# Attention scores with the row maximum among the contraction rows

## The diff under test

Keys are staged as four parts of 16 a head (high, high, low, ones) and turned in 64 rows a head, two heads to a tile `kp`. Queries are turned as low, high, and eight DMAs spread them to `qp`, where each head has the rows low, high, high; the rows 48 and 49 of a head take the negated maximum's high and low part, now float32, by four DMAs (`maximum_rows`, two on SP's queue, two on ACT's). Each score product then has everything in its contraction rows, so the selecting products and the second key product go. The order on PE changes too: the maxima are turned ahead of the output product, and `heads(0)` runs ahead of `scores(0)`; on ACT `copy_k(0)` comes before the first exponentials.

```diff
         st_q = sb("at_st_q", [P, NT, NH, 2, HS])
-        st_ka = sb("at_st_ka", [P, NT, NH, 2, HS])
-        st_kb = sb("at_st_kb", [P, NT, NH, 2, HS])
+        st_k = sb("at_st_k", [P, NT, NH, 4, HS])
         qc = sb("at_qc", [P, NG, SEQ], F32R)
-        ka = [sb(f"at_ka{i}", [P, NG, SEQ], F32R) for i in range(2)]
-        kb = [sb(f"at_kb{i}", [P, NG, SEQ], F32R) for i in range(2)]
-        qm = [sb(f"at_qm{i}", [P, NG, 4, SEQ], F32R) for i in range(2)]
+        kp = [sb(f"at_kp{i}", [P, PAIRS, SEQ], F32R) for i in range(2)]
+        qp = [sb(f"at_qp{i}", [P, PAIRS, 2, SEQ], F32R) for i in range(2)]
         km = sb("at_km", [P, NG, 4, SEQ], F32R)
         cm = sb("at_cm", [P, NT, NH])
-        cb = sb("at_cb", [P, NT, 2, NH], BF16)
-        cz = sb("at_cz", [P, SEQ], BF16)
+        cb = sb("at_cb", [P, NT, 2, NH])
+        cz = sb("at_cz", [2 * NH, SEQ], F32R)
...
+        def maximum_rows(eng, par, e):
+
+            for c in range(2):
+                eng.dma_start(qp[par][bass.ds(64 * e + MAX_ROW + c, 1), :, e, :].bitcast(F32),
+                              cz[NH * c + e:NH * c + NH:2].bitcast(F32)).then_inc(max_in, 16)
+
         def stage_low(eng, f, t):
 
             eng.wait_ge(st_hi, 4 * f + 2 * t + 2)
...
-            eng.tensor_tensor(st_q[:, t, :, 1, :].bitcast(F32R), m1[:, t, 0:NH, :], st_q[:, t, :, 0, :],
+            eng.tensor_tensor(st_q[:, t, :, 0, :].bitcast(F32R), m1[:, t, 0:NH, :], st_q[:, t, :, 1, :],
                               ALU.subtract).then_inc(st_lo[t], 1)
-            eng.tensor_tensor(st_kb[:, t, :, 0, :].bitcast(F32R), m1[:, t, NH:, :], st_ka[:, t, :, 0, :],
+            eng.tensor_tensor(st_k[:, t, :, 2, :].bitcast(F32R), m1[:, t, NH:, :], st_k[:, t, :, 0, :],
...
+                if back:
+                    sp.wait_ge(cz_a, b + 1)
+                    maximum_rows(sp, par, 0)
                 if not front:
                     return
                 f, new = b + 1, 1 - par
-                for copied, count, out, src, landed in ((hd_k, 4, km, ka[new], km_in), (hd_q, 2, qm[new], qc, qm_in)):
-                    sp.wait_ge(copied, count * f + count)
-                    if isinstance(b, int) and copied is hd_q:
-                        sp.wait_ge(masks, f + 2)
-                    for j in range(4):
-                        rows = slice(32 * j, 32 * j + 32)
-                        sp.dma_start(out[rows, :, j, :].bitcast(F32), src[rows].bitcast(F32)).then_inc(landed, 16)
+                keys = kp[new][:].rearrange("p (n i) s -> p n i s", i=2)
+                sp.wait_ge(hd_k, 4 * f + 4)
+                for j in range(4):
+                    sp.dma_start(km[bass.ds(32 * j, 32), :, j, :].bitcast(F32),
+                                 keys[bass.ds(64 * (j % 2), 32), :, j // 2].bitcast(F32)).then_inc(km_in, 16)
+                if isinstance(b, int):
+                    sp.wait_ge(masks, f + 2)
+                queries = qp[new][:].rearrange("p (n i) e s -> p n i e s", i=2)
+                sp.wait_ge(hd_q, 2 * f + 2)
+                for j in range(4):
+                    row, i, e = 64 * (j % 2), j // 2, j % 2
+                    sp.dma_start(queries[bass.ds(row, 2 * HS), :, i, e].bitcast(F32),
+                                 qc[bass.ds(32 * j, 2 * HS)].bitcast(F32)).then_inc(qm_in, 16)
+                    sp.dma_start(queries[bass.ds(row + 2 * HS, HS), :, i, e].bitcast(F32),
+                                 qc[bass.ds(32 * j + HS, HS)].bitcast(F32)).then_inc(qm_in, 16)
...
-            g.memset(cz[:], 0.0).then_inc(prep, 1)
-            g.memset(st_kb[:, :, :, 1, :], 0.0).then_inc(prep, 1)
+            g.memset(st_k[:, :, :, 3, :], 1.0).then_inc(prep, 1)
...
-                    act.copy(st_q[:, t, :, 0, :].bitcast(F32R), q).then_inc(st_hi, 1)
-                    act.copy(st_ka[:, t].bitcast(F32R), k.unsqueeze(2).to_broadcast([P, NH, 2, HS])).then_inc(st_hi, 1)
+                    act.copy(st_q[:, t, :, 1, :].bitcast(F32R), q).then_inc(st_hi, 1)
+                    act.copy(st_k[:, t, :, 0:2, :].bitcast(F32R),
+                             k.unsqueeze(2).to_broadcast([P, NH, 2, HS])).then_inc(st_hi, 1)
 
                 def copy_k(t):
-                    for i, dst in ((1, ka[new]), (2, kb[new])):
-                        act.wait_ge(hd_ps, 6 * f + 3 * t + i + 1)
-                        act.copy(dst[:, :, t * P:(t + 1) * P],
-                                 ps[:, WORK + i].rearrange("p (g t) -> p g t", g=NG)).then_inc(hd_k, 1)
+                    for i in range(2):
+                        act.wait_ge(hd_ps, 6 * f + 3 * t + i + 2)
+                        act.copy(kp[new][:, 4 * i:4 * i + 4, t * P:(t + 1) * P],
+                                 ps[:, WORK + 2 - i].rearrange("p (g t) -> p g t", g=4)).then_inc(hd_k, 1)
...
-                    act.copy(cz[0:32, :], ps[0:32, PV_BANK, 0:P].bitcast(BF16)).then_inc(cz_a, 1)
+                    act.copy(cz[:], ps[0:2 * NH, PV_BANK, 0:SEQ]).then_inc(cz_a, 1)
+                    act.wait_ge(cz_a, b + 1)
+                    maximum_rows(act, par, 1)
+                if front:
+                    copy_k(0)
+                if back:
                     exponentials(0)
                 if front:
-                    copy_k(0)
                     stage(1)
                 if back:
                     exponentials(1)
...
-                    v.tensor_scalar(cb[:, :, 0, :], cm[:], -1.0, None, ALU.mult).then_inc(cb_v, 1)
+                    v.tensor_scalar(cb[:, :, 0, :].bitcast(F32R), cm[:], -1.0, None, ALU.mult).then_inc(cb_v, 1)
                     v.wait_ge(cb_v, 2 * b + 1)
-                    v.scalar_tensor_tensor(out=cb[:, :, 1, :], in0=cm[:], scalar=-1.0, in1=cb[:, :, 0, :],
-                                           op0=ALU.mult, op1=ALU.subtract).then_inc(cb_v, 1)
+                    v.scalar_tensor_tensor(out=cb[:, :, 1, :].bitcast(F32R), in0=cm[:], scalar=-1.0,
+                                           in1=cb[:, :, 0, :], op0=ALU.mult, op1=ALU.subtract).then_inc(cb_v, 1)
...
-                    for i, st in enumerate((st_q, st_ka, st_kb)):
+                    for i, (st, bank) in enumerate(((st_q, 0), (st_k, 2), (st_k, 1))):
                         if t == 0:
                             if i == 0:
                                 pe.wait_ge(v_v, NT * f + 2)
                             elif i == 1:
+                                pe.wait_ge(qk_v, NT * f + 2)
+                            else:
                                 wait_reuse(pe, o_v, z + 1)
-                            else:
-                                pe.wait_ge(qk_v, NT * f + 2)
                         elif i == 0:
                             pe.wait_ge(hd_q, 2 * f + 1)
                         else:
                             pe.wait_ge(hd_k, 4 * f + i)
-                        for n in range(NG):
-                            last = pe.transpose(ps[:, WORK + i, n * P:(n + 1) * P],
-                                                st[:, t, 4 * n:4 * n + 4].rearrange("p h c d -> p (h c d)"), idn[:])
+                        wide = 4 if i == 0 else 2
+                        for n in range(4):
+                            h = wide * (4 * max(i - 1, 0) + n)
+                            last = pe.transpose(ps[:, WORK + bank, n * P:(n + 1) * P],
+                                                st[:, t, h:h + wide].rearrange("p h c d -> p (h c d)"), idn[:])
                         last.then_inc(hd_ps, 1)
...
-                        keys = slice(0, P) if c < 2 else slice(P, SEQ)
-                        x = qm[par][:, n, 2 * c:2 * c + 2, :] if c < 2 else qm[par][:, n, :, P:SEQ]
-                        heads_ = (2 * c, 2 * c + 1) if c < 2 else range(4)
-                        width = SEQ if c < 2 else P
-                        for i, j in enumerate(heads_):
-                            pe.matmul(out[:, i * width:(i + 1) * width], selb[:, 4 * n + j, :],
-                                      cz[:, SEQ - width:SEQ], start=i == 0, stop=False, skip_group_check=True)
-                        pe.matmul(out, ka[par][:, n, keys], x, start=False, stop=False, skip_group_check=True)
-                        pe.matmul(out, kb[par][:, n, keys], x, start=False, stop=True,
-                                  skip_group_check=True).then_inc(sc_ps, 1)
+                        if c < 2:
+                            last = pe.matmul(out, kp[par][:, 2 * n + c, 0:P], qp[par][:, 2 * n + c],
+                                             start=True, stop=True)
+                        else:
+                            for i in range(2):
+                                last = pe.matmul(out[:, i * SEQ:(i + 1) * SEQ], kp[par][:, 2 * n + i, P:SEQ],
+                                                 qp[par][:, 2 * n + i, :, P:SEQ], start=True, stop=True)
+                        last.then_inc(sc_ps, 1)
...
+                    maxima(3)
                 if tail:
...
-                    maxima(3)
                 if front:
                     qkv(1)
```

(50 more changed lines are left out.)

## The program it belongs to

```python
h = s4d(...)                                   # [8, 256, 256] float32
q, k, v = split(layernorm(h) @ W_attn.T + b_attn)
q, k = rope(q), rope(k)                        # 16 heads of 16
scores = einsum('bhqd,bhkd->bhqk', q, k) / 4
w = softmax(where(causal, scores, -inf))
h = h + einsum('bhqk,bhkd->bhqd', w, v) @ W_o.T + b_o
h = h + experts(layernorm(h))
```

## The kernel as it stood

| | before |
|---|---|
| time, median of 3 runs | 675.44 us (671.81 to 676.75) |
| profiled execution, its own time | 677.73 us |
| its span | 675.9 us |
| PE busy | 478.2 us |
| DVE busy | 466.9 us |
| ACT busy | 252.2 us |
| POOL busy | 275.9 us |

### One profiled run, no edit

The page is one execution under the profiler, slowest core; times in us unless marked ns, Lnnn a source line. Parts: engine busy times, 40 slices in busy tenths (PEclk is TensorE's granted clock), DMA queues, the critical chain, the costliest instruction groups (busy, mean ns, idle before and its releaser), DMA issues. The chain is left out here.

```text
span 675.9 us, 12317 instructions
## 1 busy us (share of the span) xinstructions
PE 478.2 (71%) x3998; PEld 365.0 (54%) x3999; DVE 466.9 (69%) x897; ACT 252.2 (37%) x475; POOL 275.9 (41%) x310
## 2 busy tenths in 40 slices
PE   0014334428899999999998747769838999999910
PEld 0014334325576766667675436547626888888810
DVE  7999975868295866959566147885745777777717
ACT  0212225021525536264463416436733444444300
POOL 0099992463543525345351220321014555555310
PEclk9999568678899999999999958779878999999975
DMA  6200001110202021020211043027441222222119
GB/s 156 73 0 2 0 0 37 38 44 19 63 1 63 1 63 40 23 62 0 62 24 39 0 133 125 1 77 265 129 167 55 77 75 75 77 78 78 54 53 343
DMA packets 29354, 45.17 MB, mean 67 GB/s; under 512 B 4816, under 2 KB 20944, under 8 KB 28816
## 3 DMA queue, kind: packets, MB, share of 16 engines
q1 hardware_dynamic: 22688, 26.23, 14.2%
q0 software_dynamic: 4464, 14.42, 6.3%
q10 hardware_dynamic: 2176, 4.19, 1.7%
HBM read 27.14 MB, written 9.31 MB: 54 GB/s over the span
## 5 line engine op out<-in xcount | busy, mean ns | idle before, releaser
L750 DVE TENSOR_REDUCE at_cm<-at_ps 128x2 f32<-128x512 f32 (+1 forms) x96 | 60.3, 683 | 51.1 <-PE at_ps L929 50.4
L411 PE MATMUL s_ps<-s_a_re,s_zc 128*32 128x64 f32 x512 | 26.2, 304 | 77.9 <-DVE s_a_re L306 60.0
L640 POOL TENSOR_SCALAR_AFFINE_SELECT at_pt<-at_pt 128x512 f32<-128x512 f32 x64 | 42.7, 678 | 61.0 <-ACT at_pt L678 58.8
L678 ACT ACTIVATE at_pt<-at_ps 128x512 f32<-128x512 f32 x96 | 56.0, 601 | 19.6 <-PE at_ps L955 17.2
L1696 POOL DMA_INDIRECT ex_xin<-x_scratch,fetch_i x39 | 37.8, 969 | 57.3 <-SPq L1607 37.3
L411 PEld LDWEIGHTS s_ps<-s_a_re,s_zc 128*32 128x32 f32 x512 | 18.2, 167 | 79.0 <-issue 79.0
L1747 PE MATMUL ex_ps<-w_all,ex_h_hi 128*128 x156 | 59.3, 414 | 0.4 <-issue 0.4
L1702 POOL DMA_INDIRECT y_scratch<-ex_y,place_i x39 | 38.4, 985 | 50.3 <-DVE ex_y L1825 50.3
L623 POOL TENSOR_TENSOR at_m<-at_qk,at_rope 128x256 f32<-128x256 f32 x32 | 33.8, 1076 | 61.1 <-DVE at_qk L758 61.1
L1730 PE MATMUL ex_ps<-w_all,ex_x_hi 128*128 x156 | 49.7, 400 | 1.2 <-DVE ex_x_lo L1800 0.8
L1783 ACT CAST ex_h_hi<-ex_ps 128x512 fp32r<-128x512 f32 x39 | 22.9, 587 | 73.0 <-PE ex_ps L1737 73.0
(11 more groups left out here) (275 smaller groups left out, 1428.1 us busy)
## 6 DMA issues: line engine op xcount, KB each, us to landing
ro_wst<-in_rw SPq DMA_DIRECT2D x16, 512.0 KB, 3.7
at_km<-at_ka SPq DMA_DIRECT2D x32, 128.0 KB, 2.6
at_qm<-at_qc SPq DMA_DIRECT2D x32, 128.0 KB, 2.5
co_y<-y_scratch ACTq DMA_DIRECT2D x8, 512.0 KB, 7.1
x_scratch<-shared_place POOLq DMA_DIRECT2D x4, 512.0 KB, 3.0
shared_place<-in_b_all POOLq DMA_DIRECT2D x1, 2048.0 KB, 7.6
out<-h_all SPq DMA_DIRECT2D x8, 256.0 KB, 5.5
s_c_re<-in_x_t SPq DMA_DIRECT2D x2, 512.0 KB, 7.5
```

What stands on the lines that cost most here:

```text
L411: last = pe.matmul(ps[half][32 * j:32 * j + 32, 64 * q:64 * q + 64], zc[half][:, 4 * q + j, :], a[half][:, 4 * q + j].rearrange("p b l -> ...
L640: g.affine_select(out=d, in_=d, compare_op=ALU.is_ge, fill=0.0, base=0, pattern=[[0, 4], [1, P]], channel_multiplier=-1).then_inc(msk_g, 1)
L678: act.activation(pt[n % 2][:, c * 512:(c + 1) * 512], ps[:, SCORE + u % 4, :], ACT.Exp, scale=1.0 / math.sqrt(HS)).then_inc(ex_a, 1)
L750: v.tensor_reduce(dst, ps[:, SCORE + u % 4].rearrange("p (h k) -> p h k", h=4 if c == 0 else 2), AX_X, ALU.max).then_inc(mx_v, 1)
```

## Forecast, written ahead of the run

DVE was to bound the maxima half, unchanged at 13.05 us, and ACT the rest, falling from 15.7 to about 13.5 us. Roughly 2.2 us a batch over 8 batches gave 17 us, hence 659 us, between 646 and 675.

## Measured

The edit cost 1.2% of the run time.

| | before | after |
|---|---|---|
| time, median of 4 runs | 675.04 us | 682.64 us (681.27 to 684.14) |
| ratio, with 95% interval | | 1.0125 (1.0091 to 1.016) |
| profiled execution, its own time and span | 677.73, 675.9 us | 684.14, 682.4 us |
| PE busy | 478.2 us | 446.2 us |
| DVE / ACT / POOL busy | 466.9 / 252.2 / 275.9 us | 466.9 / 243.4 / 272.1 us |

What follows compares the result with a forecast made beforehand.

Steps and rivals of the forecast that it cites:

- What PE gives back: Scores of a group of four heads: 2.24 us becomes about 0.8 us, 5.8 us a batch, little of it on the path.
- What bounds the score half next: Rest of a batch: ACT becomes the limit, 9 to 10 us behind about 4; 15.7 falls to about 13.5 us.
- The hop: New DMA of the maxima into the contraction rows: 2.52 us to land, partly covered by output product and head transposes.
- The maxima half: The batch's half with the maxima: DVE works without a gap for 13.05 us, and all of that work stays.
- The clock: Addition to the slower side: a clock that falls as PE works less; no size given.
- The strongest other side: Hop well over 2.52 us, PE idle at negated maxima, bubbles per group: half 16.2 us, kernel 680; over 1% slower 0.08.

## Afterwards

### Why the prediction was wrong

The forecast was 659 us, and the kernel took 682.6. Main cause, stated outright: the new order of the work costs more than the shorter products give. With the DMAs of the maxima left out and the order of before, the shorter products took 664.2 us, about 9 less than the kernel before in the same set of runs (673.3). The same kernel in the changed order took 679.3 us, so the order costs 15.0 us. The maxima's DMAs add some 3 us more (682.6 against 679.3, from two sets of runs, intervals that overlap). In ratios to the kernel before that is 1.4% off, 2.2% on and 0.5% on. The three are differences along one row of kernels, so it is no test of them that they add up to the measured 1.25%. The DMAs in the order of before were never run, so what they would cost without other work ahead of the first scores is open.

In what follows a step's score half runs from the end of the negated maxima to the first product of the next maxima, and its maxima half from there to the next negated maxima.

- **What PE gives back.** The forecast took a group of score products from 2.24 us to about 0.8. It is 0.87 us in the changed kernel (265.24 to 266.11), so this size was right, and so was the remark that little of it is on the path. In the kernel before with half of the key products left out, 2.8 us of PE work a step, a score half lost 1.4 us and the kernel 2%; PE then waited 0.7 to 0.8 us a step for the keys of the next maxima.
- **What bounds the score half next.** The forecast named ACT and put this part of a step, which it counted up to DVE's first maximum, at 13.5 us instead of 15.7. This is the step that failed. The part took 15.5 us (256.02 to 271.52), because the bound was a term that the forecast didn't have: second staging, second head transposes, key copies, and four DMAs that spread the keys for the next step, 4.6 us from issue to use. This chain had some 0.6 us to spare before the change and none after; PE waited 1.2 to 1.8 us for it at the end of every full step. With the key DMAs issued 9 us ahead of their use (of the keys at hand, so that the maxima are wrong) and all else as changed, the kernel took 670.3 us and ACT with the masks did end the part, at 14.2 us (252.37 to 266.56), where the kernel before took 15.6 at the same place. So the bound that the forecast named comes second, and even then the step gives 1.4 us and not 2.2.
- **The hop.** The forecast read a row of 2.52 us as the time that a DMA takes to land. That row is four DMAs issued one after another; the maxima's own took 3.2 us from first issue to first use. The sum had about 4 us to the first exponential, and it came at 4.7 us, against 1.9 before, so this term was nearly right in size. What it missed is what hangs on it: the key DMAs start 10.2 us behind the negated maxima, where without the hop and in the old order they start at 8.8. Without the transfers, but in the changed order, the exponentials still start at 4.0 us.
- **The maxima half.** The forecast said that all of its work stays and so does its length, 13.05 us of DVE's time (13.8 with the first product ahead of it). The work stayed, the length didn't: this is the second step that failed. The last maxima moved ahead of the output's transposes, which left DVE 0.58 us without work, 0.66 us a full half with what follows and 1.3 us in the last one; put back, the half was 13.8 us again at full clock, and the last one 10.4. This move lies ahead of the negated maxima, so it hides nothing of the transfer behind them. And in three of the six full halves and in the last PE ran at a low clock after its wait for the keys, which costs 1.6 us each and 1.5 in the last.
- **The clock.** The forecast named it as an addition without a size. After 1.2 us without work the granted clock was 0.60 of full speed over 3.75 us, and four transposes took 1.06 us where they take 0.60; with five products that nobody reads put into the idle, the clock stayed at 1.00 and every full half took 14.5 us. The Trainium skill's page "TensorE: Matmul & The Clock Gate", section "HAM oscillation — how this bites in real kernels", tells of a kernel whose waits for DMA send the clock to its lower level again and again. That agrees with this trace in four halves of seven; in the others a wait as long did nothing. In the whole kernel's time the filled idle shows less clearly: 679.0 us, with an interval that overlaps the changed kernel's.
- **The strongest other side.** The forecast gave slower by over 1% a chance of 0.08 and its price as 680 us, through a dear hop, idle PE at the negated maxima and bubbles in each group. That the time came near is luck. PE does stand idle 1.54 us at the negated maxima, but from the fourth step on the score half ended no later than before, and the loss lies in the other half.

The whole in the trace, at the end of the attention: three maxima halves longer by 0.67 us, three by 2.26 and the last by 2.80 make 11.6, of which 6.3 are the low clock and 5.3 the moved maxima; the score halves, of which the first is 2.1 us shorter, and the start give back 1.8. That leaves 9.8 us, as read from the two traces (398.71 against 388.95 us).

### What to carry to other kernels

Before pricing work taken from a full engine, find what would end the stage next, and how much it has to spare: take the time from issue to use of every transfer the next stage needs, and subtract what its landing takes. A transfer that no wait row names can be within 0.6 us of the bound. Where a change covers a new latency by putting other work ahead, price the work that now comes later by what hangs on it, and look at each move for itself; here the moves together cost 15 us, with the hop another 3 on top, and some 5 of the 15 go to one that hid nothing of it. What the hop costs without them wasn't measured. And idle time on TensorE ahead of a dense stretch can have a second price, the clock of the stretch behind it.

### What the runs showed of the hardware

- A row of four DMAs on one queue, 128 KB each, says 2.5 to 2.7 us in most steps, and it is the issuing only: each took about 0.62 us, and where PE waited for the data they were in use 4.5 to 4.8 us behind the first issue from the fourth step on (5.0 in the third, where the issuing took 3.08 us). The Trainium skill's page "DMA: Bandwidth & Descriptors", section "Issuing engines are not separate DMA queues", says that issuing from several engines saves only the sequencer's time of issuing, which it calls usually small. In this trace that time is more than half of the 4.6 us; no run here tried the split for the keys.
- TensorE's clock fell to 0.60 on average over the 3.75 us behind a 1.20 us wait, a mixture of its two levels of 1.2 and 2.4 GHz, with all of the preceding 14.7 us at 1.00. PE had been busy 11.05 of those 14.73 us. Waits as long (1.24 and 1.76 us) in the two steps before left it at full speed. Four kernels with such waits had 3, 3, 1 and 1 low halves of 6; the kernel before and the three others in which the wait was gone, filled, or some 0.75 us long had none. A fall also came behind another wait: in the kernel with the keys spread early, the clock was 0.57 on average from 200 to 204 us, inside a score half, behind a wait of 1.25 us for the maxima's DMAs. Which steps are hit can't be read from the program. Whether it also widens the spread of times (675.6 to 687.7 us for one kernel) isn't shown, since each kernel has one trace.
- The four small DMAs of the maxima, 8 KB each on two queues, took 3.2 us from first issue to first use (256.89 to 260.05) and held ACT's sequencer for 1.34 us. From the end of the issuing to the use it was 1.7 us, hardly less than the 1.9 us of the large ones (268.81 to 270.75).
